# Scores of two of four batches as stacked bf16 products instead of 32-row f32 products

**Profile.** The page is one execution under the profiler, slowest core; times in us unless marked ns, Lnnn a source line. Parts: engine busy times, 40 slices in busy tenths (PEclk is TensorE's granted clock), DMA queues, the critical chain, the costliest instruction groups (busy, mean ns, idle before and its releaser), DMA issues. The chain is left out here.

```text
span 101.1 us, 2762 instructions; the slowest of 8 cores (100.5 to 101.1 us)
## 1 busy us (share of the span) xinstructions
PE 89.7 (89%) x925; PEld 66.4 (66%) x925; DVE 77.9 (77%) x383; ACT 64.3 (64%) x144; POOL 66.7 (66%) x91
## 2 busy tenths in 40 slices
PE   5967797979999997998999999999999998978770
PEld 2334484846877867677776887898798567564660
DVE  4476969897996849998998899894977997265140
ACT  5024965999796849568996774877745967530500
POOL 7749968799061918897794398859832699505800
PEclk9999999999999999999999999999999999999998
DMA  2889995000000000000000000000100001000011
GB/s 59 163 275 221 299 285 204 11 0 0 3 6 0 0 0 10 0 0 0 3 6 0 0 0 10 0 0 0 55 3 0 0 3 55 3 3 0 0 52 52
DMA packets 3214, 4.51 MB, mean 45 GB/s; under 512 B 256, under 2 KB 2432, under 8 KB 3200
## 3 DMA queue, kind: packets, MB, share of 16 engines
q1 hardware_dynamic: 3200, 4.34, 15.2%
HBM read 3.81 MB, written 0.52 MB: 43 GB/s over the span
## 5 line engine op out<-in xcount | busy, mean ns | idle before, releaser
L682 DVE CUSTOM_DVE_ANT_0 score<-psS,relA 128x128 f32<-128x128 f32 (+1 forms) x128 | 36.8, 351 | 6.0 <-PE psS L963 5.1
L343 POOL TENSOR_TENSOR score<-negmax,score 128x256 f32<-128x256 f32 (+1 forms) x32 | 25.8, 826 | 18.2 <-DVE negmax L682 18.1
L512 ACT ACTIVATE prob<-psB 128x512 f32<-128x512 f32 x48 | 27.3, 596 | 11.9 <-PE psB L870 11.5
L870 PE MATMUL psB<-cst,score 128*128 128x128 f32 x192 | 28.0, 280 | 1.7 <-ACT prob L512 1.4
L870 PEld LDWEIGHTS psB<-cst,score 128*128 128x128 f32 x192 | 20.8, 141 | 9.8 <-issue 6.0
L504 ACT ACTIVATE score<-score,negmax 128x128 f32<-128x128 f32 (+1 forms) x52 | 20.2, 450 | 3.6 <-DVE negmax L682 3.5
L960 PE MATMUL psS<-kM,qT 32*128 32x128 f32 x128 | 10.6, 321 | 2.2 <-DVE score L694 0.7
L1000 PE MATMUL psQ<-prob,vst 128*32 128x256 f32 (+1 forms) x256 | 12.2, 329 | 0.0
L963 PE MATMUL psS<-kM,qT 32*128 32x256 f32 x128 | 11.2, 384 | 0.0
L960 PEld LDWEIGHTS psS<-kM,qT 32*128 32x128 f32 x128 | 6.8, 183 | 6.2 <-issue 1.5
L682 DVE DVE_READ_ACCUMULATOR2_ANT negmax<- 128x1 f32 x128 | 10.4, 81 | 0.0
(11 more groups left out here) (128 smaller groups left out, 142.0 us busy)
## 6 DMA issues: line engine op xcount, KB each, us to landing
relA<-in_rel_qk SPq DMA_DIRECT2D x4, 512.0 KB, 10.8
cst<-in_consts SPq DMA_DIRECT2D x1, 704.0 KB, 13.2
xin<-in_x SPq DMA_DIRECT2D x4, 128.0 KB, 5.5
out<-yo SPq DMA_DIRECT2D x3, 128.0 KB, 3.5
cst<-in_consts SPq DMA_DIRECT2D x1, 256.0 KB, 8.8
cst<-in_consts SPq DMA_DIRECT2D x1, 200.5 KB, 3.0
out<-yo SPq DMA_DIRECT2D x2, 64.0 KB, 1.7
```

Of the source, the lines that this page charges most:

```text
L343: ins = nc.gpsimd.tensor_tensor(rows, top, rows, ALU.subtract)
L512: nc.scalar.activation(prob[:, g % HELD, i], bank[f"psB{i % 2}"][:], ACT.Exp).then_inc(s_prob, 1)
L682: ins = nc.vector.tensor_tensor_reduce(out=score[:, g % 2, j, keys], in0=bank[f"psS{j}"][:, keys], in1=relA[:, n % HEADS, SEQ - (t + 1) * ...
L870: return nc.tensor.transpose(dst, src, ident)
```

**Timings so far.**

- time, median of 3 (lowest to highest): 103.64 us (102.45 to 105.54)
- profiled execution: its time, its span: 102.89 us, 101.1 us
- busy share of TensorE, VectorE, GpSimd, ScalarE: 89%, 77%, 66%, 64%
- granted TensorE clock: 0.98 to 1.00 of full on every core
- shortest f32 product record of 256 columns (L1047): 379 ns
- shortest bf16 product of 512 columns (L879): 379 ns
- mean of 128x512 f32 on GpSimd (L335), on ScalarE (L512): 1.04 us, 0.60 us
- DMA: 4.51 MB, nearly all before 18 us

**Computes.**

```python
xn = layernorm(x)                                  # (32, 256, 128)
# attention block on xn: 16 heads of 8 channels, causal with a relative bias
q, k, v = split(layernorm(xn, ln1) @ in_proj_w.T + in_proj_b, 3)
scores = einsum('bhqd,bhkd->bhqk', q, k) / sqrt(8) + mask(rel_pos)
o = einsum('bhqk,bhkd->bhqd', softmax(scores), v)
x1 = xn + o @ out_w.T + out_b
s = x1 + relu(layernorm(x1, ln2) @ w1.T + b1) @ w2.T + b2
# gate: r, k, v products over a mix of xn and xn one token before
g = silu(sigmoid(xr @ W_r.T) * (square(relu(xk @ W_k.T)) @ W_v.T))
out = x + s * g
```

**Modification.** Of the third and fourth batch, q and k are projected in steps 3 and 6 instead of 5 and 9 and kept as f32 in `whole`. Each is split into three bf16 parts (ScalarE rounds, GpSimd subtracts), stored to DRAM, and read back so that each head has on its partitions six blocks of 8 rows: the pairs high-high, high-mid, high-low, mid-high, mid-mid, low-high; the other 80 rows are zeros. A head's scores are then one bf16 product of 128 rows per query tile, the heads one after another. kM of these batches is gone. The epsilon addition of the second layernorm moves from VectorE to GpSimd, and some products of the gate move by a step.

```diff
+STACKED = range(2, BATCHES)
+PARTS = 3
+STACK = PARTS * (PARTS + 1) // 2 * HEAD_DIM
...
+            def fill_rows(n):
+                for stack in (qst, kst):
+                    shape = [TILE - STACK, HEADS * SEQ // 512, 512]
+                    sp.dma_start(stack[STACK:TILE, n].rearrange("p (a h) q -> p a (h q)", h=2),
+                                 idle[STACK:TILE].unsqueeze(1).to_broadcast(shape)).then_inc(s_stack[n], 16)
+            def store_parts(n):
+                for c, made in enumerate((s_hi, s_mid, s_low)):
+                    sp.wait_ge(made, n + 1)
+                    for i in range(2):
+                        sp.dma_start(parts_dram[n, i, c].rearrange("d h q -> h d q"),
+                                     parts[:, n, c, i]).then_inc(s_pout[n][c], 16)
+            def load_stack(n):
+                for c in range(PARTS):
+                    first = (0, 3, 5)[c] * HEAD_DIM
+                    rows = slice(first, first + (PARTS - c) * HEAD_DIM)
+                    sp.wait_ge(s_pout[n][c], 16 * 2)
+                    part = parts_dram[n, 1, c:c + 1].rearrange("c d h q -> c d (h q)")
+                    sp.dma_start(kst[rows, n], part.to_broadcast(
+                        [PARTS - c, HEAD_DIM, HEADS * SEQ])).then_inc(s_stack[n], 16)
+                for c in reversed(range(PARTS)):
+                    first = (0, 3, 5)[c] * HEAD_DIM
+                    rows = slice(first, first + (PARTS - c) * HEAD_DIM)
+                    sp.dma_start(qst[rows, n], parts_dram[n, 0, 0:PARTS - c].rearrange(
+                        "c d h q -> (c d) (h q)")).then_inc(s_stack[n], 16)
...
+            sp.wait_ge(s_idle, 1)
+            fill_rows(0)
+            store_parts(0)
+            load_stack(0)
+            fill_rows(1)
+            store_parts(1)
+            load_stack(1)
...
+            def remains(n):
+                pool.wait_ge(s_whole, 2 * n + 2)
+                pool.wait_ge(s_hi, n + 1)
...
+                nc.gpsimd.tensor_tensor(rest[:], whole[:, n], parts[:, n, 0], ALU.subtract).then_inc(s_rest, 1)
+            def low(n):
+                pool.wait_ge(s_mid, n + 1)
+                nc.gpsimd.tensor_tensor(parts[:, n, 2], rest[:], parts[:, n, 1], ALU.subtract).then_inc(s_low, 1)
...
             def power2(b):
+                pool.wait_ge(s_mv2, b + 1)
+                nc.gpsimd.tensor_scalar(lnb[:, 0], mv2[:, :, 1], EPS, 0.0, ALU.add, ALU.add).then_inc(s_var2, 1)
...
                 if s == 5:
                     square(0)
+                    low(0)
+                if s == 4:
+                    remains(0)
                 if s == 6:
-                    keys_apart(2)
+                    differences(1)
                 if s == 7:
-                    differences(1)
+                    remains(1)
                 if s == 8:
+                    low(1)
                     without_down(0)
                 if s == 10:
-                    keys_apart(3)
-                if s == 11:
                     square(1)
...
+            def high(n):
+                act.wait_ge(s_whole, 2 * n + 2)
+                nc.scalar.activation(parts[:, n, 0], whole[:, n], ACT.Copy).then_inc(s_hi, 1)
+            def middle(n):
+                act.wait_ge(s_rest, n + 1)
+                nc.scalar.activation(parts[:, n, 1], rest[:], ACT.Copy).then_inc(s_mid, 1)
...
                 if s == 4:
+                    queries(2)
+                    keys(2)
                     turned(3)
                     turned0(3)
                 if s == 5:
+                    middle(0)
+                if s == 6:
                     tanh_r(0)
-                if s == 6:
-                    queries(2)
-                    keys(2)
+                if s == 7:
+                    queries(3)
+                    keys(3)
+                if s == 8:
+                    middle(1)
...
-                dve.wait_ge(s_mv2, b + 1)
-                nc.vector.tensor_scalar(lnb[:, 0], mv2[:, :, 1], EPS, None, ALU.add).then_inc(s_var2, 1)
...
+            def stacked_scores(g, n, grp):
+                for j in range(GROUP):
+                    ps = claim_scores(g, j)
+                    h = GROUP * j + grp
+                    nc.tensor.matmul(ps[:, 0:TILE], qst[:, n, h, 0:TILE], kst[:, n, h, 0:TILE], start=True, stop=True)
+                    nc.tensor.matmul(ps[:, TILE:SCORES], qst[:, n, h, TILE:SEQ], kst[:, n, h, :], start=True,
+                                     stop=True).then_inc(s_sps, 1)
...
+                if b in STACKED:
+                    if grp == 0:
+                        pe.wait_ge(s_stack[b - 2], 16 * (2 + 2 * PARTS))
+                    stacked_scores(g, b - 2, grp)
+                    return
...
+                if s == 3:
+                    project_qk(2)
+                if s == 5:
                     mix_r(0)
-                if s == 5:
-                    project_qk(2)
                 if s == 6:
                     mix_y(0)
+                    project_qk(3)
...
-                if s == 9:
-                    project_qk(3)
```

**Predicted.** The prediction took steps 8 to 15 to follow TensorE, with VectorE not far behind; -1.1 (scores), -0.5 (epsilon), -0.5 (step 7) and +0.8 (copies) made about -1.3 us, hence 102.3 us, between 100.2 and 104.6.

**Effect.** Change in run time: +8.8%.

The kernel after takes 114.28 us (median of 4, 112.33 to 116.4), against 104.59 us for the kernel before on the same chip (median of 4, 102.45 to 107.21): a ratio of 1.088, with a 95% interval of 1.064 to 1.111. The profiled execution took 112.33 us, and its slowest core (core 2) has a span of 110.5 us. The ratio leaves out runs in which part of the chip ran slower: without them the kernel after took 111.2 to 112.7 us (one further run among them) and the kernel before 102.5 to 103.6, and the experiments' times are to be held against these.

The account below looks back on a forecast made before the run.

Parts of the forecast that it names:

- the strongest way to slower: DRAM trip before step 8: 64 KB store 1.7 us, 450 KB read; if 10 us in all, TensorE stalls in both batches.
- sum of -1.3 us: Whole kernel: -1.1 (scores), -0.5 (epsilon addition), -0.5 (step 7), +0.8 (ScalarE copies, waiting for GpSimd), about -1.3 us.
- the 10 us: Assumed length of the DRAM trip in the stall case, third part ready near 36 us, step 8 at about 45 us.
- The 106 us given for a stall: Time if the DRAM trip takes 10 us in all and TensorE stalls in both batches; slower by over 2%: chance 0.19.
- a score group: Steps 8 to 15: products of a step 0.82 us, or 0.64 with weight loads hidden, against 0.87; 0.4 to 1.8 us in all.
- its sum had 1.1: Steps 8 to 15: the shorter score groups, entered as -1.1 us in the sum.
- a key mask gone before step 7: GpSimd, step 6: of two lost keys_apart of 1.79 us, this one comes before a late step 7; -0.5 us.
- copies and subtractions: Steps 4 to 8: four ScalarE copies of about 0.6 us, some waiting for GpSimd's subtractions of about 1.04 us; +0.8 us.
- The epsilon addition on GpSimd: Second layernorm: moved from VectorE, it frees VectorE and shortens the last chain by about 0.5 us.

**Why the prediction was wrong.**

The forecast was 102.3 us, a little faster; 114.28 us were measured, a ratio of 1.088.

**The main cause is the transfers that the new scores need, not the scores.** With the parts neither stored nor read, and zeros in the stacks, all engine work staying, the kernel took 1.000 of the time before (103.53 against 103.22 us). With the trip through DRAM back, its key reads split and no zero rows, it took 1.060 (109.49 us; some 1.5 us of that are the products over 48 rows which that kernel needs); with the zero rows and unsplit reads, the change itself, 1.088. On the traces, from the slowest core of the changed kernel (110.5 us) to core 0 of the kernel without the trip (100.4 us, granted clock 1.00):

| stretch | changed | no trip | difference |
|---|---|---|---|
| until step 4 starts: constants late, clock low | 29.09 | 26.02 | +3.07 |
| steps 4 to 7, without the wait | 19.51 | 19.35 | +0.16 |
| wait for the stack before step 8 | 6.61 | 0 | +6.61 |
| step 8, at 0.50 to 0.64 of the clock | 6.36 | 4.54 | +1.82 |
| step 9 to the start of step 15 | 25.79 | 27.32 | -1.53 |
| the rest | 23.14 | 23.17 | -0.03 |
| sum, us | 110.5 | 100.4 | +10.1 |

The -1.53 is no merit of the trip: without it TensorE waits 1.1 us for exponentials in these steps, with it they are ready after the long wait. Nor do the lines come off one by one: with the late start mended alone, the wait before step 8 grew.

**The trip was seen and mis-sized.** The prediction named it as the strongest way to slower: the third part ready near 36 us, 450 KB to be read, 10 us in all, step 8 at about 45 us, 106 us if it failed. It gave slower by over 2% a chance of 0.19, and in its sum of -1.3 us the trip stood at nothing. Measured: the third part was ready at 39.66 us, because the start was 3 us later and GpSimd took the square of the gate first (at 37.08 us with no zero rows at the start). The stack landed at 55.16 us, 15.5 us later. Three things were not in the 10 us. SyncE issues every store before the first read, so all 768 KB are read behind the last part, not 450. The repeated key reads are narrow: split into six reads of 8 rows each, they took the reads from 14.3 to 11.5 us, the wait on the slowest core from 6.6 to 3.8 us and the time to 109.04 us. And even these need 11.2 us with nothing beside them, about 70 GB/s, while the loads of the kernel before run at 275 to 299 GB/s in the best slices of its page. Near the end of the reads 2.4 of 16 DMA engines are busy with the repeats and 6.9 without, yet the bytes only rise from 53 to 66 GB/s. Why each engine moves less when more are busy is open: the order, the zero rows and the repeat were varied, but not how many partitions a read writes.

The Trainium skill, "DMA: Bandwidth & Descriptors", section "Rules for kernel authors", says that an outermost dimension of size c below 16, such as a leading repeat of c copies, keeps a whole DMA on at most c engines. The key reads had such repeats of 3 and 2, and the 2.8 us that splitting saved, with 2.4 engines busy before it and 6.9 after it, agree with that; which engines a read used is not shown.

**The zero rows were left out of the sum.** They are 2.6 MB in all, and no term stood for them. Issued right behind the constants, 1.28 MB of them made TensorE wait 2.35 us for the constants and then run at a clock of 0.69 from 22 to 25 us. Held back until the constants had landed, step 4 started at 26.27 us instead of 29.09. But that alone gave no time (111.93 us, where the change took 111.2 to 112.7), as the stack landed hardly earlier and the wait before step 8 grew to 8.5 us. The zero rows of the fourth batch, though issued right behind the reads, were not what made those long: held until the reads had landed, they left the reads at 13.7 us, and the time at 116.28 us. With the key reads split, the time is 109.04 us with the zero rows where the change has them and 109.38 with both held back: no run shows that moving them saves time.

**The price of a wait was counted once.** The 106 us given for a stall name no slower clock after it. Behind the 6.6 us wait TensorE ran at 0.50 of its clock, the lower of its two levels (1.2 GHz), then at 0.64 on average, and step 8 took 1.8 us more. In one execution of the kernel with the trip alone, a core that waited 1.54 us kept 1.00 and ended at 101.8 us, another waited 4.14 us, went on at 0.50 and ended at 107.5 us: step 8 took 3.96 us on the one and 6.92 on the other.

**The engine side was nearly right term by term, and its sum was not.** The prediction put a score group at 0.64 to 0.82 us against 0.87; it takes 0.66, so 0.21 us per step, 1.7 us over eight, where its sum had 1.1. The moved projection of 0.96 us only changes places: step 3 took 6.39 us on a core of the kernel without the trip, against 5.52 on the same core before. Steps 8 to 14 then take 1.48 us less, of which that projection is 0.96, and only some 0.5 us is gain: with the products shorter, TensorE waits 1.3 us for exponentials instead of 0.4. Steps 4 to 7, for which its sum had 0.5 us less (a key mask gone before step 7) and 0.8 more (copies and subtractions), take 0.45 us more (19.35 against 18.90). The epsilon addition on GpSimd was to shorten the last chain by 0.5 us; from the end of the mean and variance to the power it is 0.41 us, against 0.28 before, and GpSimd's wait for VectorE there is 3.83 us against 4.00: it waited for the mean and variance, not for the addition. All in all -0.4 us on this core, and 1.000 in the time.

So the step that failed is the trip's length and its chance: 10 us were taken from the size of one 64 KB store and not from how the reads are issued and spread. They were 15.5 us, TensorE waited 6.61 us for them and then ran at half its clock.

**What to carry to other kernels.**

A detour through DRAM is sized from the last producer to the last landing: in the order in which one queue issues stores and reads, by rows with the same shape of transfer, not by bytes; here 768 KB into 48 partitions took 11 to 16 us on the slowest cores. Whatever fills the unused rows is traffic too and needs its own term and its own place in the queue, though here moving it gave nothing as long as the trip ended last. And a shorter product group is a gain only where no other engine ends the next wait: 1.7 us less of products gave at most 0.4 us of span here, and nothing in the time.

**What the runs showed of the hardware that was not expected.**

- Zero rows issued at 8.56 us held up constants issued before them on the same queue, at 7.51 us: those reached TensorE at 21.91 us, and by 18.51 us where the zero rows were held back. Being issued earlier did not protect them.
- The cores of one chip, with the same program, waited 1.5 to 4.1 us for the same trip in one execution, with the span of a core between 101.8 and 107.5 us; the kernel before spread over 0.6 us (100.5 to 101.1).
- With nothing beside them, 768 KB in reads of 8 KB rows into 8 to 24 partitions each took 11.2 us, about 70 GB/s. Near the end 6.9 of 16 DMA engines moved 66 GB/s, where 2.4 moved 53 with the repeated reads: more engines at once, and each of them slower. The 64 KB stores of the parts landed in a median of 2.1 us.
- Products over 48 rows instead of 128, between others over 128, were not cheaper: a score group took 0.76 us instead of 0.66 (61.76 to 62.52 us on core 3 of that run), and steps 9 to 14 took 27.32 us instead of 25.80.
